# Second attention: two heads' scores from separate 64-row halves, joint maxima, queries formed ahead

**Profile.** How to read it: one execution, slowest core, us unless ns; L and a number is a source line. 1 busy time by engine, 2 the same in 40 slices (tenths; PEclk the granted TensorE clock), 3 DMA queues, 4 the chain that set the end, 5 groups by cost and what they waited for, 6 DMA issues and landing times. The chain is left out here.

```text
span 487.4 us, 10362 instructions; the slowest of 8 cores (480.9 to 487.4 us)
## 1 busy us (share of the span) xinstructions
PE 425.3 (87%) x4023; PEld 360.3 (74%) x4023; DVE 316.1 (65%) x659; ACT 207.2 (43%) x446; POOL 130.9 (27%) x212
## 2 busy tenths in 40 slices
PE   0665979999999999999999899998998898779884
PEld 0554868888898888888888788886877667566662
DVE  2566547878778787787877887768311436895331
ACT  2312526364463654637536366362532132205440
POOL 5574113223132432324313223220010115111000
PEclk9956789999999999999999999999989975888996
DMA  5457974847738455486567843837320140000000
GB/s 137 102 136 164 204 191 123 223 144 183 182 98 220 128 136 127 124 219 159 146 176 159 225 114 91 214 81 203 112 85 3 48 146 2 0 0 2 1 8 8
DMA packets 47766, 58.80 MB, mean 121 GB/s; under 512 B 8854, under 2 KB 42342, under 8 KB 47718
## 3 DMA queue, kind: packets, MB, share of 16 engines
q1 hardware_dynamic: 46886, 57.51, 45.9%
q10 hardware_dynamic: 832, 0.63, 0.6%
HBM read 30.28 MB, written 0.20 MB: 63 GB/s over the span
## 5 line engine op out<-in xcount | busy, mean ns | idle before, releaser
L642 DVE TENSOR_REDUCE mx<-psum 100x4 f32<-100x1444 f32 x64 | 105.9, 1655 | 22.7 <-PE psum L815 22.7
L510 ACT ACTIVATE prob<-psum 128x800 f32<-128x800 f32 x96 | 75.5, 845 | 24.1 <-PE psum L836 24.0
L836 PE MATMUL psum<-qstack,kstack 128*128 128x200 f32 x384 | 58.6, 289 | 2.0 <-ACT prob L510 1.4
L836 PEld LDWEIGHTS psum<-qstack,kstack 128*128 128x128 f32 x384 | 51.1, 195 | 6.6 <-ACT prob L510 4.8
L882 PE MATMUL psum<-e 128*128 128x256 f32 x224 | 55.0, 390 | 0.0
L769 PE MATMUL psum<-wctx,cparts 128*128 128x256 f32 (+1 forms) x255 | 49.3, 329 | 0.0
L882 PEld LDWEIGHTS psum<-e 128*128 128x128 f32 x224 | 41.1, 193 | 6.8 <-issue 2.1
L229 DVE SCALAR_TENSOR_TENSOR cparts<-cparts,negupper,ctx 128x362 fp32r<-128x362 f32 x18 | 23.5, 1305 | 27.0 <-ACT cparts L219 27.0
L769 PE MATMUL psum<-cparts,wctx 128*128 128x362 f32 x180 | 40.6, 361 | 0.3 <-DVE klo L617 0.3
L769 PEld LDWEIGHTS psum<-wctx,cparts 128*128 128x128 f32 x255 | 39.8, 212 | 1.1
L815 PE MATMUL psum<-khi,qhi 32*100 32x362 f32 x256 | 27.6, 421 | 11.9 <-DVE mx L642 11.9
(11 more groups left out here) (229 smaller groups left out, 719.4 us busy)
## 6 DMA issues: line engine op xcount, KB each, us to landing
kstack<-khi SPq DMA_DIRECT2D x128, 90.5 KB, 3.5
e<-in_w1T SPq DMA_DIRECT2D x16, 512.0 KB, 4.3
e<-in_w SPq DMA_DIRECT2D x16, 512.0 KB, 6.9
qstack<-qhi SPq DMA_DIRECT2D x128, 50.0 KB, 2.0
ctx<-in_ctxT SPq DMA_DIRECT2D x17, 361.0 KB, 3.9
kstack<-klo SPq DMA_DIRECT2D x64, 90.5 KB, 3.4
qstack<-qlo SPq DMA_DIRECT2D x64, 50.0 KB, 2.0
xs<-in_x SPq DMA_DIRECT2D x1, 1200.0 KB
```

The costliest lines, as they stand in the source:

```text
L510: nc.scalar.activation(prob[:, mc, 8 * h:8 * h + 8, :].rearrange("p (g j) s -> p g (j s)", g=2), psum[:, 2 * h:2 * h + 2, 0:4 * S], ACT.Ex ...
L642: nc.vector.reduce_max(mx[:, 8 * c + a:8 * c + 8:2], psum[0:S, 0:4, 0:M], AX.X).then_inc(quad_free, 1)
L836: last = nc.tensor.matmul(bank(2 * h + q // 2, 4 * S)[:, 2 * S * (q % 2):2 * S * (q % 2) + 2 * S], kstack[:, b % 2, h, q, chunk[mc]], qsta ...
```

**Old kernel.**

| what | value |
|---|---|
| median of 3 runs, lowest, highest | 496.34, 489.45, 496.55 us |
| the profiled execution | 489.16 us |
| span in its profile, slowest core | 487.4 us (cores 480.9 to 487.4) |
| TensorE busy in the span | 425.3 us (87%) |
| VectorE busy | 316.1 us (65%) |
| ScalarE busy | 207.2 us (43%) |
| busy TensorE, VectorE, ScalarE in 445 to 455 us | 9.15, 3.79, 4.81 us of 10 |
| the same in 455 to 465 us | 8.36, 3.95, 3.63 us of 10 |
| granted TensorE clock, 435:445, 445:475, 475:487.4 us | 0.83, 1.00, 0.65 of full |

**Task.**

```python
q = (x @ Wq).reshape(B, Sq, h, d).transpose(0, 2, 1, 3)          # h = 8, d = 64
k = (context @ Wk).reshape(B, -1, h, d).transpose(0, 2, 1, 3)
v = (context @ Wv).reshape(B, -1, h, d).transpose(0, 2, 1, 3)
scores = jnp.einsum('bhid,bhjd->bhij', q, k) * d ** (-0.5)
attn = jax.nn.softmax(scores, axis=-1)
out = jnp.einsum('bhij,bhjd->bhid', attn, v)
out = out.transpose(0, 2, 1, 3).reshape(B, Sq, h * d)
return out @ Wo + bo
# x = x + tanh(g_xattn[1]) * that;  x = x + tanh(g_ffn[1]) * ffn(layernorm(x))
```

**Patch.** It writes the queries of both batches, scaled, into a tile without masks, one row of the tile a head's dimension. Two heads' scores become two products over rows 0 to 63 and 64 to 127, into two banks; their maxima are one operation. Pairs alternate between banks 0, 1 and 2, 3. Bank 4 alone holds transposed probabilities. The queries of batch 1 are formed in its own bank between heads 6 and 7 of batch 0. The output of batch 0 is drained and transposed a little later.

```diff
-        qz1 = sb("qz1", [128, 4, 2, S])
-        negmax = sb("negmax", [S, H1]); den1 = sb("den1", [S, H1]); rden1 = sb("rden1", [S, H1])
+        q1 = sb("q1", [128, NB, 4, S])
+        negmax = sb("negmax", [S, H1]); den1 = sb("den1", [S, NB, H1]); rden1 = sb("rden1", [S, H1])
...
-        a_full = [sem(f"a_full{i}") for i in range(3)]; a_free = [sem(f"a_free{i}") for i in range(3)]
-        t_full = [sem(f"t_full{i}") for i in range(2)]; t_free = [sem(f"t_free{i}") for i in range(2)]
+        a_full = [sem(f"a_full{i}") for i in range(2)]; a_free = [sem(f"a_free{i}") for i in range(2)]
+        t_full = sem("t_full"); t_free = sem("t_free")
...
-        A3 = ["q"] + [f"s{i}" for i in range(H1)]
-        F3 = ["sc", "gT", "y2", "x3T", "oT", "y", "x4T", "out"]
...
-        def t3(h, b):
-
-            return (H1 * b + h) % 2, (H1 * b + h) // 2
+        F3 = ["sc", "gT", "y2", "x3T", "q", "oT", "y", "x4T", "out"]
+        PAIRS = H1 // 2
+
+        def a3(p, b):
+
+            return p % 2, (PAIRS * b + p) // 2
...
 
                 def exponential(b, h):
 
-                    k, n = a3(f"s{h}", b)
-                    act.wait_ge(negmax_ready, H1 * b + h + 1)
-                    nc.scalar.activation(p1[:, h % 4, :], bank(k, M, parts=S), ACT.Exp, bias=negmax[:, h:h + 1],
-                                         accum_out=den1[:, h:h + 1]).then_inc(a_free[k], 1)
+                    k, n = a3(h // 2, b)
+                    act.wait_ge(negmax_ready, PAIRS * b + h // 2 + 1)
+                    nc.scalar.activation(p1[:, h % 4, :], bank(2 * k + h % 2, M, parts=S), ACT.Exp, bias=negmax[:, h:h + 1],
+                                         accum_out=den1[:, b, h:h + 1]).then_inc(a_free[k], 1)
 
                 def drain_transposed(b, h):
 
-                    k, n = t3(h, b)
-                    act.wait_ge(t_full[k], n + 1)
-                    nc.scalar.activation(pT1[:, h, :, :], bank(3 + k, 3, S), ACT.Copy).then_inc(t_free[k], 1)
+                    act.wait_ge(t_full, H1 * b + h + 1)
+                    nc.scalar.activation(pT1[:, h, :, :], bank(4, 3, S), ACT.Copy).then_inc(t_free, 1)
...
                 for b in range(NB):
                     exponential(b, 0)
                     exponential(b, 1)
-                    if b >= 1:
-                        drain(b - 1, "oT", oT[:], bank(5 + b, 4, S))
                     for h in range(H1):
                         if h + 2 < H1:
                             exponential(b, h + 2)
                         drain_transposed(b, h)
+                        if b >= 1 and h == 0:
+                            drain(b - 1, "oT", oT[:], bank(5 + b, 4, S))
...
-                def mask_queries(b):
-                    k, n = a3("q", b)
-                    dve.wait_ge(a_full[k], n + 1)
-                    nc.vector.tensor_tensor(qz1[:], bank(k, 4, S).unsqueeze(2).broadcast_to([128, 4, 2, S]),
-                                            headmask1[:].unsqueeze(1).unsqueeze(3).broadcast_to([128, 4, 2, S]),
-                                            ALU.mult).then_inc(a_free[k], 1)
-
-                def maxima(b, *heads):
-                    for h in heads:
-                        k, n = a3(f"s{h}", b)
+                def scale_queries(b):
+
+                    dve.wait_ge(f_full[b], f3("q") + 1)
+                    nc.vector.tensor_scalar(q1[:, b], bank(6 + b, 4, S), D1 ** -0.5, None, ALU.mult).then_inc(f_free[b], 1)
+
+                def maxima(b, *pairs):
+                    for p in pairs:
+                        k, n = a3(p, b)
                         dve.wait_ge(a_full[k], n + 1)
-                        nc.vector.tensor_reduce(negmax[:, h:h + 1], bank(k, M, parts=S), AX.X, ALU.max,
+                        nc.vector.tensor_reduce(negmax[:, 2 * p:2 * p + 2], psum[0:S, 2 * k:2 * k + 2, 0:M], AX.X, ALU.max,
                                                 negate=True).then_inc(negmax_ready, 1)
...
                 softmax(1)
                 cross(1)
                 halve(1, 4)
-                mask_queries(0)
+                scale_queries(0)
                 dve.wait_ge(late_full, len(LATE))
                 for mo in range(2):
-                    nc.vector.tensor_tensor(prod[:, mo, :], bank(3 + mo, D), prod[:, mo, :], ALU.add).then_inc(late_added, 1)
+                    nc.vector.tensor_tensor(prod[:, mo, :], bank(4 + mo, D), prod[:, mo, :], ALU.add).then_inc(late_added, 1)
                 halve(1, 2, 1)
                 maxima(0, 0)
                 weigh(1)
-                maxima(0, 1, 2, 3, 4)
+                maxima(0, 1)
+                maxima(0, 2)
                 after_ffn(1)
-                maxima(0, 5)
+                maxima(0, 3)
                 norm_apply(1, 0, ln3_rstd, xl3_ready)
-                maxima(0, 6, 7)
+                scale_queries(1)
+                maxima(1, 0)
                 weigh_values(0)
-                mask_queries(1)
-                maxima(1, 0, 1, 2, 3, 4)
+                maxima(1, 1)
                 after_xattn(0)
-                maxima(1, 5)
+                maxima(1, 2)
                 norm_apply(0, 1, ln4_rstd, xl4_ready)
-                maxima(1, 6, 7)
+                maxima(1, 3)
                 residual(0, "out", 3)
                 weigh_values(1)
                 after_xattn(1)
...
                 def queries(b):
-                    k, n = a3("q", b)
-                    need(pe, a_free[k], n)
-                    pe.wait_ge(f_free[b], f3("x3T") + 1)
-                    for mo in range(4):
-                        for j in range(2):
-                            last = nc.tensor.matmul(bank(k, 4, S)[:, mo, :], wq1[:, j, 128 * mo:128 * mo + 128], xT[:, j, :],
-                                                    start=j == 0, stop=j == 1)
+
+                    def emit():
+                        for mo in range(4):
+                            for j in range(2):
+                                last = nc.tensor.matmul(bank(6 + b, 4, S)[:, mo, :], wq1[:, j, 128 * mo:128 * mo + 128], xT[:, j, :],
+                                                        start=j == 0, stop=j == 1)
+                        return last
+                    put(b, "q", emit)
+
+                def scores(b, p):
+                    if p == 0:
+                        pe.wait_ge(f_free[b], f3("q") + 1)
+                    k, n = a3(p, b)
+                    need(pe, a_free[k], 2 * n)
+                    for j in range(2):
+                        rows = slice(64 * j, 64 * j + 64)
+                        last = nc.tensor.matmul(bank(2 * k + j, M, parts=S), q1[rows, b, p, :], kT1(b, p)[rows, :], start=True, stop=True)
                     last.then_inc(a_full[k], 1)
 
-                def scores(b, h):
-                    if h == 0:
-                        qk, qn_ = a3("q", b)
-                        pe.wait_ge(a_free[qk], qn_ + 1)
-                    k, n = a3(f"s{h}", b)
-                    need(pe, a_free[k], n)
-                    nc.tensor.matmul(bank(k, M, parts=S), qz1[:, h // 2, h % 2, :], kT1(b, h // 2), start=True,
-                                     stop=True).then_inc(a_full[k], 1)
-
                 def transposed(b, h):
-                    k, n = t3(h, b)
-                    if n == 0:
+                    if b == 0 and h == 0:
                         pe.wait_ge(late_added, 2)
-                    need(pe, t_free[k], n)
-                    sk, sn = a3(f"s{h}", b)
-                    pe.wait_ge(a_free[sk], sn + 1)
+                    need(pe, t_free, H1 * b + h)
+                    k, n = a3(h // 2, b)
+                    pe.wait_ge(a_free[k], 2 * n + h % 2 + 1)
                     for mc in range(3):
-                        last = nc.tensor.transpose(bank(3 + k, 3, S)[:, mc, :], p1[:, h % 4, chunk[mc]], ident[0:S, 0:S])
-                    last.then_inc(t_full[k], 1)
+                        last = nc.tensor.transpose(bank(4, 3, S)[:, mc, :], p1[:, h % 4, chunk[mc]], ident[0:S, 0:S])
+                    last.then_inc(t_full, 1)
...
                 def attend(b, h):
                     if h == 0:
                         need(pe, pv_free, b)
-                    k, n = t3(h, b)
-                    pe.wait_ge(t_free[k], n + 1)
+                    pe.wait_ge(t_free, H1 * b + h + 1)
...
                     pe.wait_ge(e_loaded[e % 2], 32 * (e // 2) + 32)
                     for mo in range(2):
                         for k in range(4):
-                            last = nc.tensor.matmul(bank(3 + mo, D), e1[:, e % 2, k, 128 * mo:128 * mo + 128], e2[:, e % 2, k, :],
+                            last = nc.tensor.matmul(bank(4 + mo, D), e1[:, e % 2, k, 128 * mo:128 * mo + 128], e2[:, e % 2, k, :],
...
                 pe.wait_ge(own_free, 7)
+                queries(0)
                 for b in range(NB):
-                    queries(b)
-                    for h in range(2):
-                        scores(b, h)
-                    if b >= 1:
-                        put_o(b - 1)
```

(23 more changed lines are left out.)

**After the run.** New time over old: 1.0257, so slower.

| | before | after |
|---|---|---|
| median | 495.74 us (486.98 to 496.55) | 504.91 us (498.25 to 507.88) |
| ratio, 95% interval | | 1.0257 [1.0175, 1.034] |
| spans of the cores in the profiled execution | 480.9 to 487.4 us | 487.3 to 496.5 us |
| first queries to last weighting ("the stage"), mean of cores | 39.0 us | 47.6 us |
| of which at 1.2 GHz, mean of cores | 1.3 us | 20.8 us |

The ratio compares only executions in the faster of two states of the chip (after the change three of six: 498.25, 503.64 and 505.09 us), and its interval leaves open whether the loss is over 2%.

What follows compares the result with a forecast made beforehand. TensorE was taken to pace the last stage, about 434 to 474 us. Longer loops and pipe filling, against filled gaps, the batch wait and masking, were netted to about 1 us less: 495.0 us, range 488.0 to 498.5.

Steps and rivals of the forecast that it cites:

- The tail: After the last weighting of values: 13 us that the change does not touch.
- way to the other side: Last stage: pair's products run serially (+2 to 4 us), TensorE gets 1.2 GHz; about 509 us, chance of slower 0.05.
- The overlap of the two 64-row products: Scores in the last stage: a pair takes about 0.65 us instead of 1.30, TensorE does 5.2 us less.
- The longer loop: Loop per pair in the last stage: 3.45 us, 0.25 to 0.45 us more; 1.5 to 2.7 us over six loops.
- Maxima: In each pair's loop: about 0.93 us for two of 361 elements, against 0.55 us for one.
- The gap between the batches: Between the two batches: the 1.08 us wait goes, as queries are formed and scaled under the last heads.
- filling the pipe: At the second batch's start: filling its pipe costs 0.5 to 1 us.
- its own terms: Last stage: loops 1.5 to 2.7 us, gaps filled 1.3, pipe 0.5 to 1, batch wait 1.08, first masking 0.45.

**Why the prediction was wrong.**

The forecast was 495.0 us, between 488.0 and 498.5 us, with a chance of 0.05 for slower by over 2%. Measured were 504.91 us and a ratio of 1.0257 [1.0175, 1.034].

**The main cause is TensorE's clock.** In the stretch from the first queries of the second attention to its last weighting (the stage: 39.0 us before, 47.6 us after), TensorE was granted 1.2 GHz for 1.3 us in the mean of the cores before the change, and for 20.8 us after it. Two cores of one execution show the price: 23.9 us at 1.2 GHz with a stage of 48.8 us, 10.2 us with a stage of 43.7 us, so 0.37 us for each microsecond at 1.2 GHz. That makes 0.37 x (20.8 - 1.3) = 7.2 us of the mean stage's growth of 8.5 us. The test is that added work cures it: with 34 products that nobody reads put where TensorE waits, nothing else altered, seven of eight cores kept 2.4 GHz throughout the stage, it took 39.4 to 40.1 us on them, and the kernel came back to 1.0038 [0.9989, 1.0086] of before. The tail, which the change was to leave alone, grew by 1.1 us in the mean, and there too the granted clock fell, from 0.82 to 0.69 of full in the mean of the cores. The Trainium skill, "TensorE: Matmul & The Clock Gate", Part 1, says that an activity monitor switches the array between 1.2 and 2.4 GHz by how busy it has recently been; by that rule, these runs agree.

**The step that failed: the sum took every duration at the full clock.** The prediction added up rows of the kernel before, where TensorE had hardly a gap, and kept the clock of those rows for a kernel that gives it 4 us less work (33.0 us busy in the stage before, 29.1 us at the full clock in the changed form with two transposed banks) and 4.0 us more waiting (6.0 to 10.0 us). The prediction did name the fall to 1.2 GHz, in its way to the other side, with 509 us, but tied it to the pair's products not overlapping and gave it a chance of 0.05. They overlapped, and the clock fell nevertheless. Its price of some 12 us was above the 7.2 us of the mean and the 8.9 us (48.8 - 39.9) of the slowest core.

**Which waits lose the clock.** Both kinds, those at a batch's start and those inside its loop. The changed kernel, and what was altered in it; the last three columns are of one profiled execution each, the first two of them means of its cores:

| altered | ratio to before, 95% interval | at 1.2 GHz | waits of TensorE | stage at the full clock |
|---|---|---|---|---|
| nothing | 1.0257 [1.0175, 1.034] | 20.8 us | 10.0 us | 39.9 us (worked out) |
| unread products in all waits | 1.0038 [0.9989, 1.0086] | 0.9 us | 3.5 us | 39.4 to 40.1 us |
| unread products at the two batches' starts only | 1.0156 [1.0064, 1.0249] | 8.3 us | 7.4 us | 40.0 us |
| two banks for transposed probabilities | 1.0096 [1.0036, 1.0157] | 8.1 us | 9.2 us | 38.1 us |
| a maximum per head | 1.0088 [1.0035, 1.014] | 6.4 us | 9.0 us | 37.9 to 38.0 us |
| both of these | 1.0108 [1.0001, 1.0215] | 6.0 us | 7.3 us | 36.3 to 36.4 us |
| score products issued twice | 1.0106 [1.0022, 1.019] | 6.8 us | 8.5 us | 42.5 to 42.8 us |

With unread products at the starts alone, 8.3 us at 1.2 GHz are left, and the first low stretch begins 17 us or more into the stage instead of 6.8 to 7.5 us: the waits in the loop suffice. With both pieces of the loop undone, 6.0 us are left, on five of six cores from 6.8 to 7.5 us into the stage on, right behind the wait for the batch's first exponential: the starts suffice. Whether the smaller work of TensorE adds to it is not shown, as issuing the products twice filled a part of the waits too. The sum of the waits alone does not rank the rows, and the intervals of the last five ratios overlap. How the low stretches of a given core come to be 0 or 10 us in the same program was not settled.

**The overlap of the two 64-row products: right, in size too.** A pair was to cost TensorE what one product of 128 rows did. At a batch's start four products of 64 rows took 1.46 us, and two of 128 rows had taken 1.46 us. Over the stage, at the full clock, the score products kept TensorE busy for 12.2 us before and for 6.4 us in the changed form with two transposed banks, 1.9 times less, so the 5.2 us less that were forecast came as 5.8. The Trainium skill, "TensorEngine Tiling (Array Packing)", Theoretical Speedup, gives up to 2x for a contraction of 64 rows. The trace agrees, at 1.9. What the forecast missed is the time until the maxima can start: 0.81 us behind a pair instead of 0.65.

**The longer loop: right, and undersized.** It was to take 3.45 us per pair and took 3.77 us at the full clock: the products 0.81 us instead of 0.65, and the transposes, which now start after a wait, 0.48 us instead of 0.26, less 0.07 us of handing over. The single bank of transposed probabilities and the joint maxima were named as its causes, and undoing each brought 1.8 and 1.9 us at the full clock, undoing both 3.5 us. Maxima were forecast at 0.93 us and took 0.92.

**The gap between the batches: nearly right.** The wait of 1.08 us for the second batch's queries was to go and shrank to 0.17 us. But a new wait of 1.18 us, for the first exponential, stands right behind it, where before the scores of three heads and the other batch's transposes kept TensorE at work. The prediction had this wait at 0.5 to 1 us, for filling the pipe.

**The plain sum would have been a near miss.** The prediction put the net at 1 us less, though its own terms (1.5 to 2.7, less 1.3, plus 0.5 to 1, less 1.08 and 0.45 us) give 0.8 us less to 0.9 us more. The stage at the full clock was 0.8 us longer. So of the error of about 10 us, some 2 us are durations and their sum, 7 us the clock in the stage, and 1 us the longer tail.

**What to carry to other kernels.**

Where TensorE sets the pace at its full clock, price a change that takes work from it, or puts short waits between its matmuls, also with every later matmul at half the clock, and give that case a real chance: here no wait in the changed stage was longer than 1.9 us, and the clock cost 7.2 us where the waits, set against the work saved, cost 0.8 us. Test it by filling the waits with work that nobody reads; if the time comes back, and the granted clock with it, it was the clock. And when a bank is given up to join two operations, walk the loop once with the joint operation ahead of everything that needs its first half.

**What the hardware showed that was not expected.**

- Cores of one execution, with one program, differ widely in the clock that they are granted: 10.2 to 26.1 us at 1.2 GHz in the stage, spans of 487.3 to 496.5 us. In the changed kernel with one maximum per head three cores had none and five 10.2 us. Nothing here shows what decides it.
- A low stretch outlasts the waits that go before it. In the slowest core it held from 440.3 to 450.5 us, after TensorE had been busy for 6.47 of the 10 us from 430 to 440 us, and from 440 to 450 us it was busy for 8.68 of 10 us, its matmuls taking twice as long.
- Two concurrent 64-row products of 361 columns took 0.85 us at the full clock, a single 128-row product 0.77 to 0.80 us; back to back, four of the first kind took 1.46 us and two of the second 1.46 us.
- With two banks for the transposed probabilities and one maximum per head the stage was shorter than before in the mean (38.7 against 39.0 us), and the kernel was still at 1.0108 of before. In its profiled execution the slowest core had begun the stage at 438.1 us, the others at 428.0 to 433.6 us, and was behind already in the first attention. A ratio of whole kernels on eight cores carries such late cores with it; the stage by itself is read from each core's windows.
